# Ten places in place of six in the ring of loaded rows of the expert layers

## What was changed

`X_RING` goes from 6 to 10. SP issues ten loads ahead of the first store instead of six, and behind the store of slot j it issues the load for slot j + 10 instead of j + 6. There are ten `rows_loaded` semaphores instead of six. `xs` takes columns 2048 to 4627 of `arena` instead of 2048 to 3595; nothing else of the stage lies there.

```
-X_RING, Y_RING = 6, 4
+X_RING, Y_RING = 10, 4
```

## The computation

```
router_logits = x_flat @ router_w + router_b
topk_weights, topk_indices = jax.lax.top_k(router_logits, k=TOP_K)
...
sorted_tokens = x_flat[sorted_token_idx]
ff_gate = jax.lax.ragged_dot(sorted_tokens, we_gate, group_sizes)
ff_up = jax.lax.ragged_dot(sorted_tokens, we_up, group_sizes)
activated = jax.nn.silu(ff_gate) * ff_up
ff_out = jax.lax.ragged_dot(activated, we_down, group_sizes)
ff_out = ff_out * sorted_weights[:, None]
output_flat = jnp.zeros_like(x_flat).at[sorted_token_idx].add(ff_out)
```

## Where the time went without the edit

| | us |
|---|---|
| median of 3 runs | 1249.23 (1246.72 to 1254.86) |
| the profiled execution | 1245.79, its span 1244.0 |
| PE busy | 1117.9 (90% of the span) |
| DVE busy | 1012.2 (81%) |
| POOL busy | 763.8 (61%) |
| ACT busy | 584.3 (47%) |
| loads of sorted rows, SP | 62, 129.0 KB each |
| stores of sorted outputs, SP | 62, 128.0 KB each |

### One profiled run, no edit

How to read it: one execution, slowest core, us unless ns; L and a number is a source line. 1 busy time by engine, 2 the same in 40 slices (tenths; PEclk the granted TensorE clock), 3 DMA queues, 4 the chain that set the end, 5 groups by cost and what they waited for, 6 DMA issues and landing times. The chain is left out here.

```text
span 1244.0 us, 23004 instructions
## 1 busy us (share of the span) xinstructions
PE 1117.9 (90%) x6950; PEld 799.9 (64%) x6950; DVE 1012.2 (81%) x2218; ACT 584.3 (47%) x1234; POOL 763.8 (61%) x1012
## 2 busy tenths in 40 slices
PE   7999897999999888988899998999999999989643
PEld 5666563666666768866677666678885766656412
DVE  3999755899999777668999999666667999998496
ACT  2555432555544333444455454234425555545465
POOL 2555523665477773349998887862408888896213
PEclk7999996999999899999999999999999999999885
DMA  8995020000000014521111100113501111110002
GB/s 211 377 405 215 1 77 1 1 2 1 1 14 20 26 46 115 152 65 18 18 20 20 22 24 21 33 46 92 148 11 18 18 20 20 19 13 1 1 0 68
DMA packets 82350, 74.12 MB, mean 60 GB/s; under 512 B 10009, under 2 KB 69826, under 8 KB 82114
## 3 DMA queue, kind: packets, MB, share of 16 engines
q1 hardware_dynamic: 65346, 60.13, 15.2%
q0 software_dynamic: 16896, 12.64, 5.8%
HBM read 26.97 MB, written 45.78 MB: 58 GB/s over the span
## 5 line engine op out<-in xcount | busy, mean ns | idle before, releaser
L771 POOL TENSOR_TENSOR arena<-arena,zinv 128x1024 f32<-128x1024 f32 (+1 forms) x128 | 238.8, 1866 | 58.5 <-DVE zinv L1301 58.1
L1939 PEld LDWEIGHTS OX<-arena,pT 128*128 128x128 f32 x1792 | 211.7, 193 | 54.7 <-issue 54.1
L1939 PE MATMUL OX<-arena,pT 128*128 128x128 f32 x1792 | 231.4, 281 | 10.2 <-ACT pT L1043 7.2
L1277 DVE TENSOR_REDUCE nmax<-S 128x16 f32<-128x1024 f32 (+1 forms) x128 | 139.7, 1092 | 32.3 <-PE S L1939 22.0
L1939 PE MATMUL S<-arena,xT 128*128 128x512 f32 (+1 forms) x320 | 162.3, 605 | 1.1 <-ACT arena L1023 0.8
L2136 PE MATMUL PT<-ident,arena 128*128 128x128 f32 x896 | 126.3, 282 | 17.9 <-POOL arena L771 17.6
L2136 PEld LDWEIGHTS PT<-ident,arena 128*128 128x128 f32 x896 | 100.0, 143 | 65.6 <-POOL arena L771 53.9
L1043 ACT ACTIVATE pT<-PT 128x512 f32<-128x512 f32 x224 | 123.9, 598 | 30.5 <-PE PT L2136 29.9
L1297 DVE TENSOR_REDUCE zsum<-arena 128x16 f32<-128x1024 f32 (+1 forms) x128 | 137.8, 1076 | 0.0
L1288 DVE TENSOR_TENSOR arena<-S,nmax 128x1024 f32<-128x1024 f32 (+1 forms) x128 | 136.0, 1063 | 0.0
L982 ACT ACTIVATE arena<-arena 128x1024 f32<-128x1024 f32 (+1 forms) x128 | 121.0, 945 | 23.6 <-DVE arena L1288 22.8
(11 more groups left out here) (349 smaller groups left out, 2300.8 us busy)
## 6 DMA issues: line engine op xcount, KB each, us to landing
x_sorted<-q_in SPq DMA_DIRECT2D x37, 387.0 KB, 11.9
y_sorted<-q_in SPq DMA_DIRECT2D x37, 384.0 KB, 9.0
arena<-x_sorted SPq DMA_DIRECT2D x62, 129.0 KB, 2.3
y_sorted<-arena SPq DMA_DIRECT2D x62, 128.0 KB, 2.1
x<-in_x SPq DMA_DIRECT2D x4, 512.0 KB, 7.4
out<-x SPq DMA_DIRECT2D x8, 256.0 KB, 2.3
x<-y_sorted,pos POOLq DMA_INDIRECT x96, 3.3
moe_flat<-in_L_gate_up_T SPq DMA_DIRECT2D x1, 1280.0 KB, 7.5
```

The source lines that it names most:

```text
L771: pool.tensor_tensor(pr, pr, z, ALU.mult).then_inc(s.probs_done, 1)
L1277: dve.tensor_reduce(nmax[:, p, 0:H], sc, AX.X, ALU.max, negate=True).then_inc(s.max_done, 1)
L1939: return pe.matmul(out, lhsT, rhs, start=start, stop=stop)
```

## Measured

New time over old: 0.9932, so faster.

| | before | ten places |
|---|---|---|
| median of 20 runs, us | 1247.39 (1240.9 to 1254.86) | 1239.49 (1232.87 to 1244.23) |
| ratio | | 0.9932, interval 0.9912 to 0.9952 |
| span of the profiled execution, us | 1244.0 | 1241.9 |

The kernel is 0.68% faster: 8.5 us, with an interval of 6.0 to 11.0 us. The interval is clear of no change; the gain is smaller than the 1% that the prediction took for what a measurement can tell, in the direction and nearly the size that was forecast.

What follows compares the result with a forecast made beforehand. Bound in much of the sorted stages: the load ring, whose late landings PE pays in full. 5.05 + 5.11 + 1.41 - 1.0 = 10.57 us gain, from a median of 1249.23 to 1238.7 us; range 1234 to 1246.

Steps and rivals of the forecast that it cites:

- PE's pace and the excess: Sorted stages: PE's own price is 1.38 us a slot; 28 intervals exceed it by 6.75 and 5.46 us.
- The loads' part: Share of the sorted stages' excess put to late loads, expected to go: 5.05 us in layer 1, 5.11 in layer 2.
- 1.0 for SP and DVE: Deduction for the next limit, SP's issues and DVE's lost catch-up time: between 0 and 2.5 us, taken as 1.0.
- The first interval: Between transposes of slots 2 and 3, loaded long before: 0.35 us over 1.38 in layer 1, stays; same taken for layer 2.
- What I left to DVE in layer 1: Excess behind DVE's weight preparation in slots 2 to 8, 0.51 and 0.84 us, not counted as gain: 1.35 us.
- The ring's round: From transposes of slot j to those of j+6: 9.73 and 9.45 us measured, where PE would need 8.28 us.
- The end of layer 2: Last transposes to next dense matmul: without the wait for slot 30's load the clock stays up, 2.65 instead of 4.06 us.
- More loads in front, semaphores, columns: Ten first loads end about 473.8, before SP's first store at 479.18; semaphores and columns add no loop instruction: 0 us.
- Does it last: After the sorted stages: what PE gains in them is gained at the kernel's end, since later work starts from their events.
- B: Rival: SP, with 0.06 us per slot to spare, takes over as bound through long issues; 1244 us, chance 0.12.
- C: Rival: another chain, such as POOL's weight copies or DVE's product, keeps the excess; 1247 to 1249 us, chance 0.08.
- D: Rival: DVE's output waits for the store four slots back, making the kernel slower; 1260 us, chance 0.03.

Runs made afterwards that it cites:

- load first: Against the kernel before, six places kept, SP issues the load of slot j+6 ahead of the store of slot j; ratio 0.9947 to the kernel before.
- more reads: Against ten places, SP reads the row addresses ahead of every second load and store, not every fourth; ratio 0.9954 to the kernel before.
- spread: Against ten places, DVE's preparation of layer 3's weights moved from layer 1's slots 2 to 8 to slots 2, 6, 10 to 26; ratio 0.9923 to before.
- more reads with 8 outputs: Against ten places, SP reads addresses twice as often and outputs have eight places instead of four; ratio 0.9914 to the kernel before.
- dense part: Against ten places, DVE's preparation of layer 3's weights moved out of layer 1's sorted stage to the dense matmuls ahead; ratio 0.9903 to before.
- together: Against ten places, eight output places instead of four and DVE's weight preparation moved ahead of layer 1's sorted stage; ratio 0.9914 to the kernel before.

## Looking back

### Why the prediction was right

- **PE's pace and the excess.** Right: with ten places nearly all intervals of layer 2 are 1.38 us, and the excess was the loads'.
- **The loads' part, 5.05 and 5.11 us, less 1.0 for SP and DVE.** Measured 4.63 and 5.00. The first interval stayed (483.26 - 481.52 = 1.74 us). What I left to DVE in layer 1, 1.35 us, is 1.5 us by the kernel without the preparation there. Of the 1.0 us taken off, 0.5 was needed.
- **The ring's round.** Its length was right; that it stretches with the pace, since PE works through two slots within it, was in the description and not in the figure of 9.5 us. Four places show it: 3.2 us a slot, not 2.4. For ten places it makes no difference.
- **The end of layer 2, 1.41 us.** The mis-sized term. It came in one of four profiles with loads six ahead, so it is worth some 0.35 us in the mean, and the stages' 9.6 us with it make 10.0, not the 11.0 that the whole term would give. One case in four is a thin count, but the loss is no fixed price of a late load: 1.81 us of wait with the clock falling in one, 1.64 us without it in another. The Trainium skill (TensorE: Matmul & The Clock Gate, Part 1) says of the start of a kernel that the number of matmuls at the lower clock differs from run to run; that it is so behind a wait inside a kernel is these profiles' word alone.
- **More loads in front, semaphores, columns: 0 us.** Right. With the places, semaphores and columns and the old distance the ratio is 0.9999. The ten loads take 6.68 us (6.1 to 7.2 in the other profiles with ten ahead), not 5.9, and are still done 4.6 us before the first store.
- **Does it last.** Yes. Against the mean of 89.5 us for both layers at six ahead, the eight faster kernels gained in their stages 9.6, 6.6, 4.7, 5.0, 9.9, 9.8, 11.2 and 11.3 us (in the order ten places, seven, load first, more reads, spread, more reads with 8 outputs, dense part, together). In the total their ratios give 8.5, 9.4, 6.6, 5.7, 9.6, 10.7, 12.1 and 10.7 us. The means are 8.5 and 9.2 us.
- **The rivals.** B fell: SP does not hold PE up. But the 0.06 us per slot that SP was to have in hand are not there: in the kernel after the stores of slots 8 to 20 of layer 2 start from 870.24 to 887.01 us, 1.40 us per slot and not 1.32, each 0.7 to 1.3 us behind its output, and only the rings keep this from PE. The sum for SP left the long issues out; the longest one named, 1.27 us, is a load's, and a store's issue in the same stage took 1.44 us. C fell by the idle that went. D did not come by itself (0.3 us of DVE's waits for stores in the profile after), but 0.165 us more of SP per slot called up its wait.

The 2 us between the forecast 10.5 and the measured 8.5 lie within the interval of 6.0 to 11.0; about 1 us of them is the clock's term, the rest is not settled. That the time itself, 1239.49 us, is within 1 us of the forecast 1238.7 is in part luck: the median of three runs that it starts from, 1249.23, is 1.8 us above that of twenty, which hides most of the gain forecast too large.

### What to carry to other kernels

Size a ring by its round in slots, not by the landing time alone: here a load lands in 2.3 us, and yet six places of 1.38 us (8.28 us) were too few, since output, queue, landing and two slots of matmuls lie in the round. One place over the median round takes most of the gain; some more take the single late transfers. After that look at the next ring on the same queue: a backlog in the queue that the loads no longer feel goes to the stores, and the distance from each output to its store shows it before anything waits. A term that a single stall in one profile shows is worth its frequency, not its size.

### What was not expected

SP's issues of one and the same load take 0.37 us and now and then 1.0 to 2.0 us (the longest with seven places: 0.8), in every profile and at changing places. Spans of profiles of nearly one program differ by up to 13 us outside the stages that were changed, while those stages repeat within 0.2 us once nothing in them waits for a transfer.
